# Three PSUM banks in turn for ScalarE's inputs, and the output projection in VectorE's bank pairs

### Which function is being tuned?

```python
q, k, v = x @ w_q, x @ w_k, x @ w_v                 # 4096 tokens, 24 channels
beta = softmax(q @ k.T, axis=-1)
x1 = x + gamma * ((beta @ v) @ w_o)
xn = (x1 - mean) / sqrt(var + eps) * norm_w + norm_b
d = argmax(select(mean gradients of xn.mean(-1)))   # scan direction of the image
h = conv3(scan(xn, d) @ fc1.T + fc1_b) + conv_b
out = x1 + unscan(gelu(h) @ fc2.T + fc2_b, d)
```

### What was edited?

Scores, the row of maxima and the transposes of the normalised tokens now share one ring of three banks (4, 5 and 7), in the order in which ScalarE reads them. The projection of a chunk takes a turn in the ring of bank pairs that the units use; both of its halves are made at once, with one reciprocal for four token tiles. Units are issued one after every second score, not two after every fourth; the sums come after the third score of a group of four. The 64 KB copies of query tiles to a buffer are gone, and units read the query matrix itself. The loops over chunks are unrolled, so chunk numbers are constants.

```diff
+ROW_AFTER = 22
+NORM_AFTER = (20, 21, 22, 23)
+XN_AFTER = (27, 29)
+SUMS_AFTER = 2
+OUT_AFTER = 5
+RING = (4, 5, 7)
...
+def ring_order():
+    order = []
+    for j in range(NCH):
+        for t in range(NT):
+            order.append(("score", j * NT + t))
+            if j < NCH - 1 and t == ROW_AFTER:
+                order.append(("row", j + 1))
+            if j >= 1 and t in XN_AFTER:
+                order.append(("xn", 2 * (j - 1) + XN_AFTER.index(t)))
+    return order
+def pair_order():
+    order, unit = [], AHEAD
+    for j in range(NCH):
+        for t in range(1, NT, 2):
+            if t // 2 < units_of(j):
+                order.append(("unit", unit))
+                unit += 1
+            if j >= 1 and t == OUT_AFTER:
+                order.append(("out", j - 1))
+    assert unit == PAIRS, unit
+    return order
...
+def ring_bank(kind, n):
+    return RING[RING_PLACE[kind, n] % len(RING)]
+def pair_bank(kind, n):
+    return 2 * (PAIR_PLACE[kind, n] % 2)
...
-        QC = sb("QC", [P, FIRST * P], F32R)
...
-        def score_bank(j, t):
-            return (4, 5, 0, 1)[t % 4] if isinstance(j, int) and j == NCH - 1 else 4 + t % 2
-        def row_bank(j):
-            return 3 if isinstance(j, int) and j == 0 else 7
...
-            def load_query(tile, k, tiles=1):
-                sp.dma_start(QC[:, k * P:(k + tiles) * P].bitcast(F32),
-                             QA[:, bass.ds(tile * P, tiles * P)].bitcast(F32)).then_inc(qt_loaded[k], 16)
...
-            def attend(b, j, with_max, with_out):
+            def attend(b, j):
                 for t in range(NT):
-                    if t % WARM == 0:
-                        act.wait_ge(pv_done, b * (NCH * NQ) + j * NQ + (t // WARM + 1))
-                    act.wait_ge(s2_done, b * (NCH * NT) + j * NT + (t + 1))
-                    nc.scalar.activation(PE_[:, t % PS_SLOTS, :], PS[:, score_bank(j, t), :], ACT.Exp).then_inc(exp_done, 1)
-                    if with_out:
-                        if t == 3:
+                    n = j * NT + t
+                    if t % OCT == 0:
+                        act.wait_ge(pv_done, b * (NCH * NO) + (n // OCT + 1))
+                    act.wait_ge(s2_done, b * (NCH * NT) + (n + 1))
+                    nc.scalar.activation(PE_[:, t % PS_SLOTS, :], PS[:, ring_bank("score", n), :],
+                                         ACT.Exp).then_inc(exp_done, 1)
+                    if j < NCH - 1 and t == ROW_AFTER:
+                        maximum_row(b, j + 1, ring_bank("row", j + 1))
+                    if j >= 1:
+                        if t == SUMS_AFTER:
                             copy_sums(b, j - 1)
-                        if t in (19, 21, 23, 25):
-                            normalise(b, j - 1, (t - 19) // 2)
-                        if t in (27, 31):
-                            copy_xnt(b, j - 1, 0 if t == 27 else 1)
-                    if with_max and t == 17:
-                        maximum_row(b, j + 1)
+                        if t in NORM_AFTER:
+                            normalise(b, j - 1, NORM_AFTER.index(t))
+                        if t in XN_AFTER:
+                            k = XN_AFTER.index(t)
+                            copy_xnt(b, j - 1, k, ring_bank("xn", 2 * (j - 1) + k))
             def attention(b):
-                maximum_row(b, 0)
-                attend(b, 0, True, False)
-                with act.Fori(1, NCH - 1) as j:
-                    attend(b, j, True, True)
-                attend(b, NCH - 1, False, True)
...
+            def add_layer0_pair(b, j):
+                dve.wait_ge(xr_loaded, b * (16 * NCH) + j * 16 + 16)
+                dve.wait_ge(stored, b * (16 * NCH) + 16)
+                dve.wait_ge(o_done, b * (2 * NCH) + j * 2 + 4)
+                bank = pair_bank("out", j)
+                ov = PS[:, bank:bank + 2, 0:2 * OW].rearrange("p h (t c) -> p h t c", c=OW)
+                nc.vector.reciprocal(RS[:, :, :], ov[:, :, :, C]).then_inc(rs_ready, 1)
+                dve.wait_ge(rs_ready, b * RECIPROCALS + (j + 1))
+                for h in range(2):
+                    for t in range(2):
+                        ins = nc.vector.scalar_tensor_tensor(
+                            X1[:, j * TC + (2 * h + t), :], ov[:, h, t, 0:C], RS[:, h, t:t + 1], XR[:, 2 * h + t, :],
+                            ALU.mult, ALU.add)
+                    ins.then_inc(x1_ready, 1)
...
-            def attend(b, j, units, with_out):
-                for u in range(max(units, 1)):
-                    if u < units:
-                        take_max(b, j * (4 * QT) + (AHEAD + u), (u // QT + FIRST) % 4, u % QT, 2 * (u % 2))
-                    if with_out:
-                        if u == 2 or units == 0:
-                            add_layer0(b, j - 1, 0)
-                        if u == 3 or units == 0:
-                            token_statistics(b, j - 1, 0)
-                        if u == 4 or units == 0:
-                            add_layer0(b, j - 1, 1)
-                        if u == 5 or units == 0:
-                            token_statistics(b, j - 1, 1)
-                    if u == 2 * QT - 1:
+            def attend(b, j):
+                def take(u):
+                    if u < units_of(j):
+                        unit = j * (4 * QT) + (AHEAD + u)
+                        take_max(b, unit, (u // QT + FIRST) % 4, u % QT, pair_bank("unit", unit))
+                for u in range(3):
+                    take(u)
+                if j >= 1:
+                    add_layer0_pair(b, j - 1)
+                take(3)
+                if j >= 1:
+                    token_statistics(b, j - 1, 0)
+                    token_statistics(b, j - 1, 1)
+                for u in range(4, 4 * QT):
+                    take(u)
+                    if j < NCH - 1 and u == 2 * QT - 1:
                         join_max(b, j + 1, j * (4 * QT) + (AHEAD + 2 * QT))
                         dve.wait_ge(nm_ready, b * NCH + j + 2)
-                    if with_out and (u == min(14, units - 1) or units == 0):
+                    if j >= 1 and u == 14:
                         sum_weighted(b, j - 1)
...
-                    ins = nc.tensor.matmul(PS[:, bank + h, :], QC[:, slot * P:(slot + 1) * P], keys, start=True, stop=True)
+                    ins = nc.tensor.matmul(PS[:, bank + h, :], QA[:, tile * P:(tile + 1) * P], keys, start=True, stop=True)
...
+            def ring_free(b, place):
+                if place < len(RING):
+                    if RING[place] == 7:
+                        pe.wait_ge(out_ready, b * NCH + 1)
+                    return
+                kind, n = RING_ORDER[place - len(RING)]
+                if kind == "score":
+                    pe.wait_ge(exp_done, b * (NCH * NT) + (n + 1))
+                elif kind == "row":
+                    pe.wait_ge(qm_ready, b * NCH + (n + 1))
+                else:
+                    pe.wait_ge(xnt_a, b * (2 * NCH) + (n + 1))
+            def pair_free(b, place):
+                if place < 2:
+                    pe.wait_ge(max_done, b * PAIRS + (AHEAD + 2))
+                    return
+                kind, n = PAIR_ORDER[place - 2]
+                if kind == "unit":
+                    pe.wait_ge(max_done, b * PAIRS + (n + 3))
+                else:
+                    pe.wait_ge(x1_ready, b * (2 * NCH) + (2 * n + 4))
...
+            def output_projection_pair(b, j):
+                pe.wait_ge(pvs_ready, b * NCH + j + 2)
+                pair_free(b, PAIR_PLACE["out", j])
+                bank = pair_bank("out", j)
+                for h in range(2):
+                    for t in range(2):
+                        ins = nc.tensor.matmul(PS[:, bank + h, t * OW:(t + 1) * OW],
+                                               PVS[:, (2 * h + t) * P:(2 * h + t + 1) * P], WO[:, :], start=True, stop=True)
+                    ins.then_inc(o_done, 1)
+            def transpose_xn_ring(b, j, k):
+                if k == 0:
+                    pe.wait_ge(xn_ready, b * NT + j * TC + (TC + 1))
+                ring_free(b, RING_PLACE["xn", 2 * j + k])
+                for t in range(TC):
+                    ins = nc.tensor.transpose(PS[0:HC, ring_bank("xn", 2 * j + k), t * P:(t + 1) * P],
+                                              XN[:, t, k * HC:(k + 1) * HC], ident[:, :])
+                ins.then_inc(xnt_done, 1)
...
-            def sums_quad(b, j, q):
-                pe.wait_ge(exp_done, b * (NCH * NT) + j * NT + (WARM * q + WARM + 2))
-                if q == 0:
+            def sums_oct(b, j, o):
+                pe.wait_ge(exp_done, b * (NCH * NT) + (j * NT + OCT * (o + 1)))
+                if o == 0:
                     pe.wait_ge(pvs_ready, b * NCH + j + 1)
-                    if isinstance(j, int) and j == 0:
+                    if j == 0:
                         pe.wait_ge(out_ready, b * NCH + 1)
-                for g in range(WARM):
-                    t = WARM * q + g
+                for i in range(OCT):
```

(184 more changed lines are left out.)

8 lines of the change are left out of this document (removed).

### What did one profiled run look like?

One profiled execution on the slowest core, in us unless ns is written; L12 is line 12 of the kernel. 1 busy time (PEld: TensorE's weight loads), 2 busy tenths in 40 slices (PEclk: granted clock), 3 DMA queues, 4 the chain that ended last, 5 costly groups with the idle time before them and its releaser, 6 DMA issues. The chain is left out here.

```text
span 2879.4 us, 47965 instructions
## 1 busy us (share of the span) xinstructions
PE 2677.8 (93%) x12860; PEld 1499.6 (52%) x12860; DVE 1963.1 (68%) x2885; ACT 1902.2 (66%) x3324; POOL 472.4 (16%) x1164
## 2 busy tenths in 40 slices
PE   6999899998999988999889998899998999999978
PEld 3454465544655446554565545655455554565536
DVE  5786587855777467784767846787477884777725
ACT  3577656775567755777557775577755777557755
POOL 0122101321012310222102220023200223002220
PEclk8999999999999999999999999999999999999989
DMA  3000210012100121001210011100211002010001
GB/s 96 23 26 23 76 40 28 26 30 68 48 27 20 30 74 44 26 25 38 59 45 25 26 50 52 46 21 25 72 35 41 26 18 83 27 42 23 22 6 44
DMA packets 140936, 112.06 MB, mean 39 GB/s; under 512 B 9546, under 2 KB 135466, under 8 KB 140810
## 3 DMA queue, kind: packets, MB, share of 16 engines
q1 hardware_dynamic: 140810, 110.35, 13.3%
HBM read 51.60 MB, written 25.17 MB: 27 GB/s over the span
## 5 line engine op out<-in xcount | busy, mean ns | idle before, releaser
L551 DVE TENSOR_REDUCE MP<-PS 128x1 f32<-128x1024 f32 (+1 forms) x1024 | 1222.3, 1219 | 421.4 <-PE PS L833 419.0
L450 ACT ACTIVATE PE_<-PS 128x512 f32<-128x512 f32 x2048 | 1104.8, 594 | 409.2 <-PE PS L916 400.0
L916 PE MATMUL PS<-QA,KA 128*128 (+1 forms) x2048 | 732.4, 438 | 20.6 <-ACT PE_ L450 13.5
L833 PE MATMUL PS<-KA,QC 128*128 128x512 f32 (+1 forms) x2048 | 664.7, 431 | 19.0 <-issue 14.7
L916 PEld LDWEIGHTS PS<-QA,KA 128*128 128x128 f32 x2048 | 349.1, 190 | 553.1 <-ACT PE_ L450 464.1
L888 PE MATMUL PS<-PE_,V 128*32 128x512 f32 x4096 | 550.2, 609 | 0.1
L833 PEld LDWEIGHTS PS<-KA,QC 128*128 128x128 f32 x2048 | 378.2, 193 | 131.7 <-issue 45.3
L1014 PE MATMUL PS<-XNT,W 96*128 (+1 forms) x768 | 364.9, 628 | 19.9 <-issue 19.9
L325 POOL TENSOR_TENSOR TMP<-ST 128x4 f32<-128x4 f32 x192 | 35.9, 203 | 1922.4 <-DVE ST L582 1922.4
L1043 PE MATMUL PS<-W,T 128*128 128x192 f32 x1536 | 284.0, 339 | 39.3 <-DVE X L720 26.9
L1043 PEld LDWEIGHTS PS<-W,T 128*128 128x128 f32 x1536 | 265.4, 198 | 63.1 <-ACT T L487 56.1
(11 more groups left out here) (81 smaller groups left out, 1772.9 us busy)
## 6 DMA issues: line engine op xcount, KB each, us to landing
XL<-in_x SPq DMA_DIRECT2D x64, 384.0 KB, 3.7
XR<-in_x SPq DMA_DIRECT2D x64, 384.0 KB, 3.3
out_x<-X SPq DMA_DIRECT2D x64, 384.0 KB, 2.6
QC<-QA SPq DMA_DIRECT2D x208, 64.0 KB, 1.9
QA<-QA SPq DMA_DIRECT2D x64, 128.0 KB, 2.3
KA<-KA SPq DMA_DIRECT2D x64, 128.0 KB, 2.4
QC<-QA SPq DMA_DIRECT2D x8, 384.0 KB, 3.0
W<-in_fc SPq DMA_DIRECT2D x2, 288.0 KB
```

What stands on the lines that cost most here:

```text
L450: nc.scalar.activation(PE_[:, t % PS_SLOTS, :], PS[:, score_bank(j, t), :], ACT.Exp).then_inc(exp_done, 1)
L551: nc.vector.tensor_reduce(where, PS[:, bank:bank + 2, :], AX.XY, ALU.max).then_inc(max_done, 1)
L833: ins = nc.tensor.matmul(PS[:, bank + h, :], QC[:, slot * P:(slot + 1) * P], keys, start=True, stop=True)
L916: nc.tensor.matmul(PS[:, score_bank(j, t), :], KA[:, t * P:(t + 1) * P], QA[:, bass.ds(j * CH, CH)], start=True, stop=True).then_inc(s2_do ...
```

### How fast was the old version?

| what | us |
|---|---|
| median of three runs | 2886.07 (2877.88 to 2888.64) |
| span of the profiled execution | 2879.4 |
| TensorE matmuls busy | 2677.8 (93%) |
| TensorE weight loads busy | 1499.6 (52%) |
| VectorE busy | 1963.1 (68%) |
| ScalarE busy | 1902.2 (66%) |
| GpSimd busy | 472.4 (16%) |

### Did it help?

Slower: a run takes 0.55% more time than it did.

The changed kernel takes 2902.59 us (median of 6 runs, 2901.07 to 2903.75), the kernel before beside it 2884.84 us, 17.8 us less by the medians; the ratio is put at 1.0055, with a 95% interval of 1.0039 to 1.0072. The forecast was 2815 us.

A forecast was written before the change was run, and what follows sets the result against it. The prediction took TensorE to bound the kernel in full chunks of attention. Its terms, 77 - 14 + 8 = about 71 us gained, gave 2815 us, between 2745 and 2885 us.

The forecast's parts named there:

- That TensorE bounds a full chunk: In a chunk with all sixteen maximum units, TensorE is busy throughout 27.7 us and runs its instructions in order.
- the 0.2 us in every group of four key tiles: Full chunks: wait for the exponential two tiles back goes with three banks; 1.6 us a chunk, 77 us in all.
- a third of the loss: Pairs of scores in full chunks: a third of 0.32 us lost is reloading weights behind the sums, which stays.
- The charge for the projection: Output projection occupies one of VectorE's two bank pairs at once: about 0.3 us a chunk taken back, 14 us.
- its strongest way to the other side: Full chunks: projection delays units 3 and 4, single units idle VectorE; 2.5 us each, about 2920 us; chance of slower 0.14.
- The last chunk "should not change": Last chunk of attention: goes from four banks to three, with no change in time claimed.
- The chunk with half the units: ScalarE is busy 17.37 of 20.0 us there; a third bank may give 1 us, 8 us in all.
- The removed query copies: Copies of query tiles ran on DMA queues beside the engines; no gain was counted for removing them.

### Why was the prediction wrong: the third bank paid for the new order, and two new waits were left?

The main cause, by medians, is in this table:

| time in us | units in pairs, sums after the fourth score | single units, sums after the third score |
|---|---|---|
| banks of before | 2885 (the kernel before) | 2986 |
| three-bank ring, projection in the bank pairs | 2899 | 2903 (the changed kernel) |

The change bought back with a bank what it had spent with the order. On the old banks the new order of units and sums costs 100 us; with it in place, the third bank is worth about the same (the changed kernel in which a score waits for the exponential two places back in the ring, as with two banks, took 3007.33 us, 105 us more, of which some 10 us belong to the edit itself). Beside the order of before there was almost no wait for the bank to remove: there the same edit moves a group of four key tiles without other jobs by 0.01 to 0.06 us. What then decides the sign are two new waits that the bank assignment made, and either is about as large as the loss of 17.8 us: with the projection moved one place forward in the ring of bank pairs, on TensorE and VectorE alike and nothing else changed, the kernel took 2876.15 us, 26.4 us less and faster than the kernel before; with a fourth bank in the last chunk alone it took 2886.52 us, 16.1 us less and level with it. The kernel without both was not run.

Point by point:

- That TensorE bounds a full chunk and that the order of its instructions sets the pace was right: it stays busy for 27.58 of 27.98 us after the change. The page on PSUM of the Trainium skill (PSUM — Partial Sum Buffer, section Engine vs sequencer instructions) says that matmuls start and complete in program order; the trace agrees, as in the changed kernel with scores that wait two places back every unit behind the held score starts later, and a plain group (four key tiles with no projection, row of maxima or transpose among them) grows from 3.06 to 3.32 us.
- The step that failed first is the 0.2 us in every group of four key tiles that the prediction put down to waits for the exponential two tiles back, 77 us in all. It was mis-sized in two ways. The group that was read (3.15 us) stood behind a row of maxima; elsewhere the kernel before had 3.10 to 3.13 us. And what scores take above the 0.23 us of a unit's product is mostly no wait: with three banks there are still 887.50 - 887.17 = 0.33 us from the last score to the sums and 885.78 - 885.43 = 0.35 us behind the first score after them, where scores otherwise follow in 0.23 us. That is the price of going from scores to sums and back, and a bank does not change it. The prediction put a third of the loss, some 0.1 us, down to it; it is 0.10 + 0.12 = 0.22 us. On the new banks with the order of before, making scores wait two places back and not three moves a plain group by 0.01 to 0.06 us; from before to after it moved from 3.10 to 3.04 us, 8 x 0.06 = 0.48 us a chunk, an estimate that takes the plain group for all eight, where 1.6 us were forecast.
- The charge for the projection, 0.3 us a chunk, was too small: it costs 1.97 us over a plain group where the two halves cost 1.42, and the 0.55 us are the wait for the pair of banks of a unit that VectorE was still reducing. A unit two groups later waits another 0.26 us. So a chunk stands at -0.48 + 0.55 + 0.26 = +0.33 us, beside the 27.96 - 27.66 = 0.30 us of the traces. The prediction named this mechanism as its strongest way to the other side, but placed it at the units behind the projection; it struck mostly at the projection itself. That its figure for that way, about 2920 us, lies near the measured time is luck: it was 120 us lost less 85 us won, where these numbers, over 48 chunks, give 0.81 x 48 = 39 us lost and 0.48 x 48 = 23 us won.
- The last chunk "should not change" with three banks for four: it did. In one image whose last chunk had the full clock in both traces it went from 21.90 to 23.60 us, and ScalarE sat idle 0.55 us in every four tiles. Over all eight images the last chunk took only 0.61 us longer in the mean, because in the kernel before six of the eight were slowed by a lower clock (last section).
- The chunk with half the units was to gain 1 us and gained 26.79 - 26.69 = 0.1 us, from its first exponential to that of the next chunk.
- The removed query copies and the unrolled loops could not be told apart, but they cannot weigh much: with both in place, the order of before and scores that wait two places back, a plain group takes 3.10 us, as in the kernel before.

By the traces an image took 2.43 us longer after the change: 1.65 in its five full chunks with a projection, 0.61 in the last chunk and 1.22 in the turn behind it with the feed-forward block, less 0.95 in the first chunk and 0.10 in the one with half the units. The turn's instructions are the same in both; most of its 1.22 us is a lower clock in four turns (last section). What shortened the first chunk stays open: no run separated it.

### What carries over to other kernels?

A buffer more is worth only the waits that the present order of the instructions leaves; before counting on it, ask of each instruction what lies between it and the one whose buffer it takes, and read more than one period of the loop. The page Perfetto Trace Analysis of the Trainium skill (section Optimizing Tensor Performance, Matmuls) advises to rotate independent groups of matmuls through different PSUM banks so that the evacuation of one overlaps the next; here the same third bank was worth 0.27 us a plain group in one order and 0.01 to 0.06 us in another. When a rare job is put into a ring of buffers in turn, place it where the buffer that it inherits was given up long ago: one place earlier was worth 26.4 us.

### What was not expected of the hardware?

Going from the score products to the sums and back costs time on TensorE without a wait that the trace shows: 0.33 and 0.35 us between starts after the change and 0.32 and 0.34 us before it, against 0.23 us from score to score in both. And the short stretches at TensorE's lower clock (granted 0.5, that is 1.2 of 2.4 GHz; 0.50 from 649.60 to 652.60 us before and from 1040.20 to 1043.20 us after) change place with the change. Windows of the kernel before, a last chunk and 4 us in it:

```profile
630.90:654.30 23.40, 21.35 (x111) 8.84 (x109) 4.02 (x11) 19.24 (x39) 7.34 (x18) 0.93 0.17 51
649.00:653.00 4.00, 4.00 (x18) 1.84 (x17) 0.95 (x1) 2.10 (x5) 3.40 (x2) 0.57 0.00 0
```

and of the kernel after, 5 us in the turn to the next image, that whole turn, and the turn of the image ahead of it, which has no such stretch there:

```profile
1039.00:1044.00 5.00, 5.00 (x19) 2.55 (x20) 3.46 (x9) 0.77 (x3) 0.00 (x0) 0.66 0.34 79
1012.80:1150.57 137.77, 122.68 (x500) 78.74 (x501) 96.44 (x172) 75.95 (x104) 7.34 (x18) 0.95 0.19 53
659.77:795.65 135.88, 121.34 (x500) 78.36 (x501) 96.38 (x172) 75.93 (x104) 7.34 (x18) 0.95 0.19 54
```

Before, such a stretch fell into six of the eight last chunks, which took 23.2 to 23.4 us against 21.9 us for the two at the full clock, about 8.5 us in all. After, every last chunk has the full clock, and the stretch fell into the turn of four of the seven images that are followed by another: these took 137.8 to 138.0 us, the other three 135.9 to 136.3 us, and all seven before 135.4 to 136.2 us. The four slow turns come to 4 x 1.9 = 7.6 of the 8 x 1.22 = 9.8 us that the turns lost. In the last chunk the full clock hides most of what three banks for four cost there, 1.7 us at the full clock and 0.61 us in the mean. The mean clock of the whole span is 0.968 in both. What moved the stretches is not shown.
